# Layer 0: the keys' convolution as two strips of 64 columns, both halves of a row into one bank

**Profiler page.** One profiled execution on the slowest core, in us unless ns is written; L12 is line 12 of the kernel. 1 busy time (PEld: TensorE's weight loads), 2 busy tenths in 40 slices (PEclk: granted clock), 3 DMA queues, 4 the chain that ended last, 5 costly groups with the idle time before them and its releaser, 6 DMA issues.

```text
span 5814.9 us, 184085 instructions
## 1 busy us (share of the span) xinstructions
PE 5401.6 (93%) x76678; PEld 3885.0 (67%) x77246; DVE 4724.6 (81%) x9870; ACT 3476.9 (60%) x6699; POOL 2924.2 (50%) x3129
## 2 busy tenths in 40 slices
PE   4999999999999997899999999999999999999999
PEld 3666667667666665566666666666666666666666
DVE  2677667767776777799999999899899899889898
ACT  1666666666666665456656656656556556556556
POOL 1444434444443444356555556556556556555555
PEclk9999999999999999899999999999999999999999
DMA  5454554544545552100100100100100100100000
GB/s 124 103 111 103 106 107 108 115 102 107 113 103 106 111 115 72 59 12 12 45 12 12 45 12 14 45 12 12 45 12 12 45 12 14 45 12 12 12 12 14
DMA packets 608088, 326.71 MB, mean 56 GB/s; under 512 B 571707, under 2 KB 573161, under 8 KB 602985
## 3 DMA queue, kind: packets, MB, share of 16 engines
q1 hardware_dynamic: 607273, 314.98, 22.7%
HBM read 206.63 MB, written 108.28 MB: 54 GB/s over the span
## 4 chain that ended last, share of the span: by engine, by line
PE 32%; DVE 26%; issue 1%; ACT 1%; DMA 0%; SPq 0%; POOL 0%; POOLq 0%; ACTq 0%
DVE part_max L1427 15%; PE o_ps L1179 8%; PE st_ps L1164 7%; PE mx_ps L1136 5%; PE st_ps L1162 4%; DVE probs_low L1026 4%; PE mx_ps L1143 2%; PE m_ps L1127 2%; DVE y_sb L1453 2%; DVE y_hl L1459 2%; PE m_ps L1192 1%; PE m_ps L1158 1%; DVE o_sb L1449 1%; DVE o_sb L1444 1%; PE m_ps L1193 1%
## 5 line engine op out<-in xcount | busy, mean ns | idle before, releaser
L1026 POOL TENSOR_TENSOR probs_low<-probs 128x512 f16<-128x512 f32 x1728 | 1830.7, 1066 | 1437.0 <-ACT probs L1327 1415.9
L1327 ACT ACTIVATE probs<-st_ps 128x512 f32<-128x512 f32 x2592 | 1522.6, 594 | 880.3 <-PE st_ps L1164 859.8
L1427 DVE TENSOR_REDUCE part_max<-mx_ps 128x1 f32<-128x512 f32 (+1 forms) x2900 | 1670.6, 624 | 50.6 <-PE mx_ps L1136 44.4
L1164 PE MATMUL st_ps<-q_hl,k_hi 128*128 128x512 f32 x2592 | 1515.3, 585 | 1.5 <-DVE q_mx L1437 1.5
L1179 PE MATMUL o_ps<-v_t,probs 128*128 128x129 f16 x10368 | 1329.2, 223 | 2.6 <-DVE o_sb L1449 2.3
L1179 PEld LDWEIGHTS o_ps<-v_t,probs 128*128 128x128 bf16 x10368 | 930.1, 98 | 519.1 <-issue 357.5
L1179 PE MATMUL o_ps<-v_t,probs_low 128*128 128x65 f16 x10368 | 1028.3, 194 | 0.0
L840 POOL TENSOR_TENSOR probs_low<-probs 128x400 f16<-128x400 f32 x576 | 491.7, 854 | 952.6 <-ACT probs L675 952.6
L1136 PE MATMUL mx_ps<-k_hi,q_hl 128*128 128x512 f32 (+1 forms) x2720 | 888.9, 383 | 26.7 <-DVE part_max L1427 26.0
L1179 PEld LDWEIGHTS o_ps<-v_t,probs_low 128*128 128x128 f16 x10368 | 860.9, 99 | 43.1 <-issue 43.1
L1026 DVE TENSOR_TENSOR probs_low<-probs 128x512 f16<-128x512 f32 x864 | 812.5, 940 | 86.0 <-ACT probs L1327 81.5
(11 more groups left out here) (161 smaller groups left out, 8434.3 us busy)
## 6 DMA issues: line engine op xcount, KB each, us to landing
g_far<-layer_g SPq DMA_DIRECT2D x96, 720.0 KB, 6.8
x_lead<-in_x_dram SPq DMA_DIRECT2D x96, 384.0 KB, 6.0
x_row<-in_x_dram SPq DMA_DIRECT2D x96, 384.0 KB, 5.2
layer_out<-z_row SPq DMA_DIRECT2D x96, 384.0 KB, 6.7
x_sb<-layer_out SPq DMA_DIRECT2D x32, 1152.0 KB, 9.2
out_dram<-res SPq DMA_DIRECT2D x144, 256.0 KB, 2.0
layer_g<-g_parts SPq DMA_DIRECT2D x96, 288.0 KB, 2.6
gr_win<-rgb_fields_padded SPq DMA_DIRECT2D x480, 33.5 KB
```

The source lines that it names most:

```text
L1026: eng.tensor_tensor(probs_low[:, kt % RING_P, :], probs[:, kt % RING_P, :], prob_high(kt), ALU.subtract).then_inc(done, 1)
L1164: pe.matmul(st_ps[:, kt % 2, :], k_hi[:, kt * P:(kt + 1) * P], q_hl[:, u, :], start=False, stop=True).then_inc(st_done, 1)
L1327: act.activation(probs[:, kt % RING_P, :], st_ps[:, kt % 2, :], ACT.Exp).then_inc(exp_done, 1)
L1427: dve.tensor_reduce(part_max[:, part:part + 1], mx_ps[:, at % MX, 0:min(SUB, KEYS - part % SUBS * SUB)], AX.X, ALU.max).then_inc(mx_reduce ...
```

**Timings so far.**

| what | before |
| --- | --- |
| time, median of 3 (lowest to highest) | 5800.75 us (5792.41 to 5818.28) |
| the profiled execution's own time; its span | 5817.06 us; 5814.9 us |
| busy over the span: PE, DVE, ACT, POOL | 93%, 81%, 60%, 50% |
| stretch 200 to 2400 us (layer 0): PE, DVE, ACT, POOL busy | 1988.96, 1553.99, 1382.71, 885.83 us of 2200 |
| granted TensorE clock in that stretch, of full speed | 0.96 |
| share of the 16 DMA engines in that stretch | 0.49 |

**Computes.**

```python
x = conv_ref_0(x, ...)   # layer 0
x = conv_ref_1(x, ...)   # layer 1
# layer 0, I = 64, C = 128, F_ = 8, T = 17, P = 96 * 96:
g  = neighborhoods(conv1x1(x, g_w, g_b))            # values
th = neighborhoods(conv1x1(x, theta_w, theta_b))    # keys: (P, I, F_*T)
ph = conv1x1(x, phi_w, phi_b)                       # queries: (P, F_, I)
f = jnp.einsum('pfc,pck->pfk', ph, th)
attn = jax.nn.softmax(f, axis=-1)
y = jnp.einsum('pfk,pkc->pfc', attn, g)
...                                                 # a second, "rgb" branch y_r
return W_y + W_y_r + x
```

**Patch.** Each half of a row goes through 64 columns of the array only: frames 0 to 3 through columns 0 to 63 into partitions 0 to 63, frames 4 to 7 through columns 64 to 127 into partitions 64 to 127 of the same bank `mc_ps`. Both matmuls stand at ct = 1; ct = 2 has none. VectorE still takes the halves at ct = 1 and ct = 2, the second from partitions 64 to 127. The queries' convolution at ct = 3 now waits for both halves to be taken, and the one at ct = 4 for the values' sum.

```diff
-            def conv_th(h, slot, bank):
-                pe.matmul(bank[:, 0:HALF], w_th[:, :], x_lead[:, slot, h * HF:(h + 1) * HF, :],
-                          start=True, stop=True).then_inc(th_done, 1)
+            def conv_th(slot, bank):
+                for h in range(2):
+                    pe.matmul(bank[h * CI:(h + 1) * CI, 0:HALF], w_th[:, h * CI:(h + 1) * CI],
+                              x_lead[:, slot, h * HF:(h + 1) * HF, :],
+                              start=True, stop=True, skip_group_check=True).then_inc(th_done, 1)
...
                 if more and ct == 1:
                     pe.wait_ge(ph_ready, r * 2 + 1)
-                    conv_th(0, lead, mc_ps)
-                if more and ct == 2:
-                    pe.wait_ge(g_summed, r + (LEAD + 1))
-                    conv_th(1, lead, mb_ps)
+                    conv_th(lead, mc_ps)
                 if ahead and ct == 3:
                     if more:
-                        pe.wait_ge(th_ready, r * 2 + (2 * LEAD + 1))
+                        pe.wait_ge(th_ready, r * 2 + (2 * LEAD + 2))
...
                 if ahead and ct == 4:
                     if more:
-                        pe.wait_ge(th_ready, r * 2 + (2 * LEAD + 2))
+                        pe.wait_ge(g_summed, r + (LEAD + 1))
...
-            def take_th(h, slot, bank, count):
+            def take_th(h, slot, count):
                 dve.wait_ge(th_done, count)
                 dve.tensor_scalar(th[0:CI, slot, 3:3 + WIDTH, h * HF:(h + 1) * HF],
-                                  bank[0:CI, 0:HALF].rearrange("p (f c) -> p c f", f=HF), B_TH[0:CI], None,
+                                  mc_ps[h * CI:(h + 1) * CI, 0:HALF].rearrange("p (f c) -> p c f", f=HF), B_TH[h * CI:(h + 1) * CI], None,
                                   ALU.add).then_inc(th_ready, 1)
```

More of the change, by code:

```diff
@@ L432, in _ @@
                 if t > 0:
-                    pe.wait_ge(th_ready, 2 * t - 1)
-                conv_th(0, t % R3, mc_ps)
-                if t > 0:
                     pe.wait_ge(th_ready, 2 * t)
-                conv_th(1, t % R3, ma_ps)
+                conv_th(t % R3, mc_ps)
             pe.wait_ge(row_loaded[0], 16)
-            pe.wait_ge(th_ready, 2 * LEAD - 1)
+            pe.wait_ge(th_ready, 2 * LEAD)
             conv_ph(0, 0, mc_ps)
@@ L745, in _ @@
                 take_g(t)
-                take_th(0, t, mc_ps, 2 * t + 1)
-                take_th(1, t, ma_ps, 2 * t + 2)
+                take_th(0, t, 2 * t + 1)
+                take_th(1, t, 2 * t + 2)
                 take_g_low(t)
@@ L807, in step @@
                     if ct in (1, 2) and more:
-                        take_th(ct - 1, slot, (mc_ps, mb_ps)[ct - 1], r * 2 + (2 * LEAD + ct))
+                        take_th(ct - 1, slot, r * 2 + (2 * LEAD + ct))
                     if ct == 2 and more:
```

**Estimate beforehand.** It took each row as bound by TensorE sharing the path with VectorE and ScalarE, plus the x_lead wait. Saving 92 x 0.15 = 14 us and a few more from four rows ahead of the loop gave 5785 us, range 5740 to 5820.

**Outcome.** Change in run time: +1.0%.

| what | before | after |
| --- | --- | --- |
| time, median (lowest to highest) | 5804.69 us (5792.41 to 5818.28, 4 runs) | 5861.41 us (5855.17 to 5874.82, 4 runs) |
| ratio, 95% interval | | 1.010 (1.007 to 1.013) |
| the profiled execution's own time; its span | 5817.06; 5814.9 us | 5855.17; 5853.0 us |
| TensorE busy over the span | 5401.6 us | 5383.4 us |
| stretch 200 to 2100 us: PE, DVE, ACT, POOL busy | 1744.88, 1343.03, 1219.36, 782.91 us | 1696.01, 1339.74, 1204.29, 706.08 us |

What follows compares the result with a forecast made beforehand.

Steps and rivals of the forecast that it cites:

- VectorE's work between the two masks doesn't depend on the removed matmul, so it stays where it is.: Up to the mask of ct = 3: second half's copy stays at 1855.71, that mask at 1856.84.
- ct = 1 should cost what it did.: Scores at ct = 1: the two halves run side by side, as sixteen records on four strips do in 0.88 us.
- What TensorE gains reaches the next row through an earlier finish of the output at ct = 4 and so an earlier x_lead load.: From ct = 4 into the next row: a third of 0.45 us counted, 0.15 us, over 92 rows 14 us.
- TensorE's 0.86 us at ct = 2: One pair of matmul records taken out of ct = 2: 0.86 us per row, 79 us over 92 rows.
- The bound of 0.45 us: Values at ct = 3 need p_t, finished at 1856.03; they began about 1856.48, so TensorE gains at most 0.45 us.
- The strongest way to the other side is that two 64-column strips don't overlap.: ct = 1 grows by 0.86 us, 79 us over 92 rows, about 5880 us; chance of slower by over 0.5%: 0.12.

Runs made afterwards that it cites:

- strips swapped: The changed kernel with the first half through columns 64 to 127 and the second through columns 0 to 63: 5874.03 us, ratio 1.0094.

**Why the prediction was wrong.**

**The main cause.** The change made VectorE read the second half of the keys from partitions 64 to 127, and that delayed a store that sets the end of every row. With this read put alone into the kernel before, without strips and with TensorE's work untouched, the kernel took 5861.96 us against 5813.13, ratio 1.0081 (1.0052 to 1.0109): 49 us, where the whole change cost 57. In the profiles the keys' copy, the values' low part behind it and the next mask then each start 0.03 us after the end of the instruction ahead; before, they started 0.05 to 0.07 us ahead of that end, by the medians. That is 0.29 us in each row (0.077 + 0.105 + 0.105), and 0.18 of it falls ahead of the values' low part. The clock is not the cause: in the rows that ran at full clock (59 of 88 before, 60 after), the values' convolution of the next row starts 0.56 us later with the change, counted from where VectorE takes the values' sum, and 0.44 us later with the read alone.

The Trainium skill, page VectorE: DVE Perf Modes, section Two Vector instructions with no wait between them, has a rule that fits: an instruction is held until all earlier ones have finished if an input starts in another group of 32 partitions than the first input that the last instruction to read the same memory took from it. By it the keys' copy is held for its PSUM input, the low part behind it for the copy's bias in SBUF, and the mask for the copy's PSUM input. The traces agree: with the bias alone read from the lower partitions, the gap ahead of the low part went back from 0.03 to -0.08 us and the other two stayed.

**"VectorE's work between the two masks doesn't depend on the removed matmul, so it stays where it is."** This is the step that failed. The removed matmul indeed didn't matter, but the changed operand of the copy did. The mask of ct = 3 came 0.47 us later in the row by the median (8.27 us against 7.79), not at the same time: 0.32 us of it lie between the low copy and the mask (1.88 against 1.56 us), the rest ahead of the mask of ct = 2.

**"ct = 1 should cost what it did."** Nearly: the strips overlap, four records in 0.87 us against two in 0.81. But their first weights are loaded only when the matmul ahead is nearly through (TensorE's weight loads stand idle for 0.55 us ahead of them), where the full-width weights had been loaded under that matmul; the scores of ct = 2 start 0.15 us later by the median. The Trainium skill, page TensorEngine Tiling (Array Packing), section Tiling Modes, says that a change of the tiling mode drains TensorE, and the late weight loads agree. In the time it can't be seen once the values' low part is made ahead of the copy of the second half: the kernel then takes 0.9935 of before with the change (0.9914 to 0.9957) and 0.9935 without it (0.9915 to 0.9956). But the equal ratios hide two things that offset each other: in rows at full clock the values' convolution starts 0.27 us later with the change (20.63 against 20.36 us), and 7 of 88 rows ran partly at half clock ahead of it, against 17. How much of the 0.27 us is the strips and how much the upper read wasn't tested.

**"What TensorE gains reaches the next row through an earlier finish of the output at ct = 4 and so an earlier x_lead load."** The wait was the right one, its cause the wrong one. The values' convolution waits for x_lead, but it starts 9.84 to 9.94 us after the issue of g_far, the load ahead of x_row and x_lead in the queue, by the mean in all seven kernels profiled, while x_lead's own issue lies 5.9 to 6.9 us ahead of it by the medians. g_far waits for the store of the values' parts, and that for the low part that VectorE makes at ct = 2. Shown by moving it: with the low part made ahead of the keys' copy in the changed kernel, x_lead was issued 0.16 us later in the row, the convolution started 0.72 us earlier (0.46 in rows at full clock), and the time went from 1.010 of before to 0.9935. So TensorE's 0.86 us at ct = 2, of which the forecast had let 0.15 us come through, gave nothing that can be seen in the time. The bound of 0.45 us that the forecast set on it, by the wait of the values at ct = 3 for `p_t`, was right in kind and misread in size: the values began at 1856.30 us, not 1856.48, so 0.27 us were to be had. After the change they do wait 0.30 us for `p_t` and begin 3.49 us after the scores of ct = 2, where before took 3.71; the 0.22 us won are then waited away, with 125.9 us of waiting for x_lead from 200 to 2200 us against 116.2. And a delay ahead of the low part was worth more than its size: 0.17 us ahead of the mask of ct = 2 and 0.20 us between it and the low part came back as 0.55 us for the row, with 0.14 us more in the landing of the store. With the upper read alone it was 0.20 us, and 0.60 us for the row (23.30 against 22.70), with 0.19 us more in that landing. Why the store lands later by the mean (its median hardly moved, 2.60 and 2.57 us before and after) wasn't tested, so this part of the loss is measured and not explained.

**"The strongest way to the other side is that two 64-column strips don't overlap."** They do. The slower side came by another way, which the prediction didn't price: what the new place of the data does to the engine that reads it.

**What to carry to other kernels.**

Packing two results into the two halves of a bank also moves what the next engine reads: look at the start partitions of the reader's operands, the pointer operands too, and at its neighbours in the queue, since a read from the upper half can hold the reader and up to two instructions behind it. To find what ends a row, don't stop at the load that is waited for: take the load ahead of it in the queue and see which interval stays constant when kernels change. Here it was enough to put the producer of a store ahead of a copy that nobody waits for soon: 0.65% off the kernel before, with the change or without it, in part because TensorE's clock, which fell around the long waits at the row's end, then fell less often. When two times agree, look whether the clock agrees too.

**What the runs showed of the hardware that wasn't expected.**

TensorE's granted clock fell from 2.4 to 1.2 GHz at one place of the row only. In the 616 rows of the seven profiles it fell 172 times, each time between 2.5 us ahead of the start of the values' convolution and 2.0 us behind it, and there TensorE had stood waiting for x_lead for 1.96 us by the mean, against 1.06 us in the rows without a fall. The next row pays: the rows that run partly at 1.2 GHz ahead of their values' convolution start it 1.1 to 1.6 us later than those at 2.4 GHz, kernel by kernel (before, 21.83 against 20.53 us). So a longer wait cost twice.

Two neighbouring VectorE instructions overlap by 0.05 to 0.10 us, and this is lost, not only at the instruction with the upper read but at the two behind it. GpSimd feels it the other way: its multiplication `f_rgb` at ct = 2 takes 0.46 us by the median in the two kernels in which VectorE's low part of the values has a gap ahead of it (the changed one and the upper read alone), and 1.14 to 1.27 us in the three in which it starts without one (before, strips swapped, bias from the lower partitions). With the values' low part made first, that VectorE instruction itself takes 0.97 us instead of 0.67, and `f_rgb` 0.91 us. The Trainium skill, page SBUF — State Buffer, section SBUF: two separate sides, says that the two engines share a pair of ports which one of them holds for a whole instruction. The two do lengthen where they overlap; but in the row of the kernel before that the timelines show, `f_rgb` runs from 1856.05 to 1857.25 us and the low part inside it takes its usual 0.68 us, which doesn't look like one of them holding the ports throughout. No run here tested it.
